# Query layout and slot order in a block attention kernel

**Trace summary.** One profiled execution on the slowest core, in us unless ns is written; L12 is line 12 of the kernel. 1 busy time (PEld: TensorE's weight loads), 2 busy tenths in 40 slices (PEclk: granted clock), 3 DMA queues, 4 the chain that ended last, 5 costly groups with the idle time before them and its releaser, 6 DMA issues. The chain is left out here.

```text
span 4325.4 us, 149851 instructions
## 1 busy us (share of the span) xinstructions
PE 4146.9 (96%) x56768; PEld 3173.9 (73%) x56768; DVE 2373.2 (55%) x4057; ACT 2747.9 (64%) x8055; POOL 1182.7 (27%) x1165
## 2 busy tenths in 40 slices
PE   7999999999999999999999997999999999999998
PEld 4666666666666666666666664999999999999997
DVE  4666666666666666666666665333333333333433
ACT  4777777777777777777777775444444444444443
POOL 2323323323233233233232322001222222222221
PEclk9999999999999999999999998999999999999999
DMA  4455555555555555555555555201022022022000
GB/s 151 134 140 137 144 140 135 150 132 143 139 138 142 141 138 147 139 136 147 139 138 140 138 139 144 117 0 78 19 97 116 0 116 116 0 116 102 15 39 40
DMA packets 737159, 485.15 MB, mean 112 GB/s; under 512 B 548842, under 2 KB 682730, under 8 KB 733164
## 3 DMA queue, kind: packets, MB, share of 16 engines
q1 hardware_dynamic: 736748, 478.67, 39.9%
HBM read 310.00 MB, written 168.57 MB: 111 GB/s over the span
## 5 line engine op out<-in xcount | busy, mean ns | idle before, releaser
L961 ACT ACTIVATE arena<-ps,gate_bias 128x128 f32<-128x128 f32 x1824 | 570.8, 364 | 864.9 <-PE ps L796 864.9
L883 ACT ACTIVATE arena<-ps,arena 128x196 f32<-128x196 f32 x2048 | 841.4, 423 | 379.1 <-PE ps L583 281.7
L796 PEld LDWEIGHTS ps<-arena 128*128 128x128 f32 x7296 | 862.3, 192 | 18.1 <-DVE arena L1182 1.8
L796 PE MATMUL ps<-arena 128*128 128x128 f32 x7296 | 863.8, 275 | 1.9 <-DVE arena L1182 1.6
L787 PE MATMUL ps<-arena 128*128 128x256 f32 x3648 | 840.1, 380 | 4.0 <-issue 4.0
L498 PE MATMUL ps<-arena 128*128 128x512 f32 x1536 | 764.2, 617 | 14.7 <-DVE arena L1027 11.4
L1036 DVE TENSOR_REDUCE arena<-ps 128x4 f32<-128x784 f32 x512 | 498.9, 974 | 462.1 <-PE ps L569 456.6
L787 PEld LDWEIGHTS ps<-arena 128*128 128x128 f32 x3648 | 671.7, 191 | 83.5 <-issue 4.4
L1281 POOL COPY arena<-arena 128x128 f32<-128x128 f32 x512 | 150.4, 294 | 1696.9 <-DVE arena L1042 1692.7
L1174 DVE TENSOR_TENSOR arena<-arena 128x256 f32<-128x256 f32 x304 | 129.3, 425 | 836.1 <-ACT arena L961 836.1
L873 ACT ACTIVATE arena<-arena 32x512 f32<-32x512 f32 x512 | 577.6, 1128 | 9.4
(11 more groups left out here) (73 smaller groups left out, 4286.5 us busy)
## 6 DMA issues: line engine op xcount, KB each, us to landing
arena<-v_scratch SPq DMA_DIRECT2D x1024, 98.0 KB
arena<-in_x SPq DMA_DIRECT2D x128, 512.0 KB, 4.5
arena<-k_scratch SPq DMA_DIRECT2D x256, 225.5 KB, 3.9
arena<-tn_scratch SPq DMA_DIRECT2D x9, 4096.0 KB, 21.4
k_scratch<-arena SPq DMA_DIRECT2D x64, 512.0 KB, 4.6
v_scratch<-arena SPq DMA_DIRECT2D x64, 512.0 KB, 4.5
t_scratch<-arena SPq DMA_DIRECT2D x256, 128.0 KB, 4.3
tn_scratch<-arena SPq DMA_DIRECT2D x256, 128.0 KB, 4.2
```

The lines of the kernel that those rows point to most:

```text
L796: last = mm(ps[:, 3 * (r // 2 % 2) + k, lo:lo + COLS], w_h[:, k, kt, P * m:P * m + P], prev[:, kt, :], start=False, stop=(m == G - 1 and k ...
L883: last = copy(probs[u % BUFS][:, s, :], ps[:, S_BANK + s // 2, 256 * (s % 2):256 * (s % 2) + KEYS], ACT.Exp, bias=nmx[u % BUFS][:, s:s + 1 ...
L961: last = nc.scalar.activation(gate[k][:, COLS * m:COLS * m + COLS], ps[:, 3 * (r // 2 % 2) + k, COLS * (G * (r % 2) + m):COLS * (G * (r % ...
```

**Starting point.**

| | before |
|---|---|
| median of 3 runs | 4328.86 us (4324.22 to 4331.85) |
| profiled execution, its own time | 4327.29 us |
| its span in the profile | 4325.4 us |
| TensorE matmuls busy, 100 to 2600 us | 2400.91 of 2500 us |
| ScalarE busy there | 1906.82 us |
| VectorE busy there | 1671.65 us |
| TensorE busy, 2950 to 4300 us (LSTM) | 1349.73 of 1350 us |
| granted TensorE clock over the span | 0.99 |

**Task.**

```python
q = einsum(wq, ln_c(x))            # 8 heads x 32, blocks of 8 x 8 queries
k, v = einsum(wkv, ln_c(x))        # windows of 14 x 14 keys around each block
attn = q * SCALE @ k + pos_bias(q) # height_rel and width_rel, by row and by column of the query in its block
attn = softmax(where(mask, min, attn))
x = x + w_out @ (attn @ v) + b_out
t = tokens(x); t = t + lstm(ln_t(t))
```

**Patch.** The 64 queries of a block pair's half are kept in `q_b` in the order (block, row, column) instead of (row, column, block), and the position terms in PSUM likewise. On TensorE, `turn_next` moves from the head of the slot to a place right in front of the scores, and `spread_next` and `weigh_next` work on slot u-3 instead of u-2. VectorE and ScalarE take their copies of the transposed probabilities later in the slot and those of the results one slot later; the end of the attention follows suit.

```diff
 # relate (TensorE)
-                qv = q_b[n[1] % 2].rearrange("p g (o r c x) -> p g o r c x", o=2, r=BLK, c=BLK)
+                qv = q_b[n[1] % 2].rearrange("p g (o x r c) -> p g o x r c", o=2, r=BLK, c=BLK)
...
-                          ps[:, (MISC_A, STAT_BANK)[pair], :].rearrange("p (g r c x) -> p g r c x", g=G, r=BLK, c=BLK))
+                          ps[:, (MISC_A, STAT_BANK)[pair], :].rearrange("p (g x r c) -> p g x r c", g=G, r=BLK, c=BLK))
...
-                        mm(rv[to, :, y, :, :], rely[dims, y, :], qv[dims, :, odd, y, :, :], start=(y == 0), stop=False,
+                        mm(rv[to, :, :, y, :], rely[dims, y, :], qv[dims, :, odd, :, y, :], start=(y == 0), stop=False,
...
-                        last = mm(rv[to, :, :, c, :], relx[dims, odd, c, :], qv[dims, :, odd, :, c, :], start=False,
+                        last = mm(rv[to, :, :, :, c], relx[dims, odd, c, :], qv[dims, :, odd, :, :, c], start=False,
 # spread_next, weigh_next alike
-                if u >= 2:
-                    weigh_values(n, u - 2)
+                if u >= 3:
+                    weigh_values(n, u - 3)
                 elif exists(row(n, -1)):
-                    weigh_values(row(n, -1), u + UNITS - 2)
+                    weigh_values(row(n, -1), u + UNITS - 3)
 # slots, each slot alike
-                turn_next(n, 1)
                 if exists(ahead):
                     keys(ahead, 0)
                     keys(ahead, 1, range(0, 1))
                 spread_next(n, 1)
+                turn_next(n, 1)
                 scores(n, 1)
                 weigh_next(n, 1)
 # place_queries (ScalarE); keep_queries writes q_b in the new order
-                     q_b[n[1] % 2][lo:lo + D, g, :].rearrange("p (o q x) -> p o x q", q=Q, o=2), ACT.Copy)\
+                     q_b[n[1] % 2][lo:lo + D, g, :].rearrange("p (o x q) -> p o x q", q=Q, o=2), ACT.Copy)\
 # step (ScalarE): keep_turned moves behind the copies of the projections and place_queries
-                    if u == 1 and exists(before):
-                        keep_wide(before, DUOS - 1)
-                    if u in (3, 5, 7):
-                        keep_wide(n, (u - 3) // 2)
+                    if u in (0, 2) and exists(before):
+                        keep_wide(before, 2 + u // 2)
+                    if u in (4, 6):
+                        keep_wide(n, (u - 4) // 2)
 # place_relative (VectorE)
-                       ps[lo:lo + D, (MISC_A, STAT_BANK)[a], :].rearrange("p (g q x) -> p g x q", g=G, x=NB // 2),
+                       ps[lo:lo + D, (MISC_A, STAT_BANK)[a], :].rearrange("p (g x q) -> p g x q", g=G, x=NB // 2),
 # step (VectorE): keep_turned moves to just before largest
-                    if u == 0 and exists(before):
-                        keep_result(before, 2)
...
+                    if u in (1, 3) and exists(before):
+                        keep_result(before, 2 + u // 2)
+                    if u in (5, 7):
+                        keep_result(n, (u - 5) // 2)
```

More of the change, by code:

```diff
@@ L636, in spread_next @@
             def spread_next(n, u):
-                if u >= 2:
-                    spread_sums(n, u - 2)
+                if u >= 3:
+                    spread_sums(n, u - 3)
                 elif exists(row(n, -1)):
-                    spread_sums(row(n, -1), u + UNITS - 2)
+                    spread_sums(row(n, -1), u + UNITS - 3)
             def weigh_next(n, u):
-                if u >= 2:
-                    weigh_values(n, u - 2)
+                if u >= 3:
+                    weigh_values(n, u - 3)
                 elif exists(row(n, -1)):
-                    weigh_values(row(n, -1), u + UNITS - 2)
+                    weigh_values(row(n, -1), u + UNITS - 3)
             def slots(n):
                 before, past, after, ahead, far = row(n, -1), row(n, -2), row(n, 1), row(n, 2), row(n, 3)
-                turn_next(n, 0)
                 if exists(after):
@@ L654, in slots @@
                 spread_next(n, 0)
+                turn_next(n, 0)
                 scores(n, 0)
                 weigh_next(n, 0)
-                turn_next(n, 1)
                 if exists(ahead):
@@ L662, in slots @@
                 spread_next(n, 1)
+                turn_next(n, 1)
                 scores(n, 1)
                 weigh_next(n, 1)
-                turn_next(n, 2)
                 if exists(ahead):
@@ L672, in slots @@
                 spread_next(n, 2)
+                turn_next(n, 2)
                 scores(n, 2)
                 weigh_next(n, 2)
-                turn_next(n, 3)
                 if exists(ahead):
@@ L682, in slots @@
                 spread_next(n, 3)
+                turn_next(n, 3)
                 scores(n, 3)
                 weigh_next(n, 3)
-                turn_next(n, 4)
                 if exists(ahead):
@@ L691, in slots @@
                 spread_next(n, 4)
+                turn_next(n, 4)
                 scores(n, 4)
                 weigh_next(n, 4)
-                turn_next(n, 5)
                 if exists(before):
@@ L702, in slots @@
                 spread_next(n, 5)
+                turn_next(n, 5)
                 scores(n, 5)
                 weigh_next(n, 5)
-                turn_next(n, 6)
                 if exists(far):
@@ L711, in slots @@
                 spread_next(n, 6)
+                turn_next(n, 6)
                 scores(n, 6)
                 weigh_next(n, 6)
-                turn_next(n, 7)
                 if exists(past):
@@ L720, in slots @@
                 spread_next(n, 7)
+                turn_next(n, 7)
                 scores(n, 7)
@@ L754, in _ @@
             end, past = (0, ROWS - 1), (0, ROWS - 2)
+            spread_sums(end, UNITS - 3)
             turn_probs(end, UNITS - 2)
+            weigh_values(end, UNITS - 3)
+            mean2(past)
             spread_sums(end, UNITS - 2)
+            turn_probs(end, UNITS - 1)
             weigh_values(end, UNITS - 2)
-            mean2(past)
-            turn_probs(end, UNITS - 1)
             spread_sums(end, UNITS - 1)
@@ L859, in keep_queries @@
                 for odd in range(2):
-                    last = copy(q_b[n[1] % 2][:, m, Q * 4 * odd:Q * 4 * odd + Q * 4].rearrange("p (r c x) -> p r c x", r=BLK, c=BLK),
-                                ps[:, (MISC_B, MISC_A)[m], :].rearrange("p (r x o c) -> p o r c x", r=BLK, o=2, c=BLK)[:, odd],
+                    last = copy(q_b[n[1] % 2][:, m, Q * 4 * odd:Q * 4 * odd + Q * 4].rearrange("p (x r c) -> p x r c", r=BLK, c=BLK),
+                                ps[:, (MISC_B, MISC_A)[m], :].rearrange("p (r x o c) -> p o x r c", r=BLK, o=2, c=BLK)[:, odd],
                                 ACT.Copy)
@@ L901, in step @@
                 for u in range(UNITS):
[L902 to L905, removed]
                     if exists(ahead):
@@ L917, in step @@
                             keep_queries(ahead, u - 6)
-                    if u == 1 and exists(before):
-                        keep_wide(before, DUOS - 1)
-                    if u in (3, 5, 7):
-                        keep_wide(n, (u - 3) // 2)
+                    if u >= 2:
+                        keep_turned(n, u - 2)
+                    elif exists(before):
+                        keep_turned(before, u + UNITS - 2)
+                    if u in (0, 2) and exists(before):
+                        keep_wide(before, 2 + u // 2)
+                    if u in (4, 6):
+                        keep_wide(n, (u - 4) // 2)
                     weigh(n, u)
@@ L947, in _ @@
             keep_turned(end, UNITS - 2)
+            keep_wide(end, DUOS - 2)
             keep_turned(end, UNITS - 1)
@@ L1066, in step @@
                 for u in range(UNITS):
-                    if u == 0 and exists(before):
-                        keep_result(before, 2)
                     if u == 1 and exists(after):
                         place_relative(after, range(1, 4))
[L1071 to L1075, removed]
+                    if u == 2 and exists(after):
+                        place_relative(after, range(5, 8))
+                    if u in (1, 3) and exists(before):
+                        keep_result(before, 2 + u // 2)
+                    if u in (5, 7):
+                        keep_result(n, (u - 5) // 2)
                     if u == 3 and exists(far):
                         centre1(far)
-                    if u in (4, 6):
-                        keep_result(n, (u - 4) // 2)
                     if u == 4 and exists(past):
@@ L1083, in step @@
                         residual(before, u - 5)
[L1084 to L1087, removed]
                     if u >= 1:
@@ L1127, in _ @@
             end, past = (0, ROWS - 1), (0, ROWS - 2)
-            keep_result(end, 2)
             keep_turned(end, UNITS - 2)
             invert_sums(end, UNITS - 1)
+            keep_result(end, 2)
             centre2(past)
```

**Outcome.** New time over old: 1.0284, so slower.

The changed kernel takes 4448.05 us (median of 4 runs, 4446.71 to 4452.71) against 4326.54 us of the kernel before beside it: a ratio of 1.0284, 95% interval 1.0268 to 1.0300, so 121.5 us slower. The profiled execution took 4452.71 us, its span is 4450.8 us.

What follows compares the result with a forecast made beforehand. The prediction took TensorE to bound the attention stage. It added 72 us of longer waits and 68 us for the strided column half to 4329 us, gave near 4465 us, and predicted 4460 us, range 4375 to 4550 us.

Steps and rivals of the forecast that it cites:

- main term: Slots 1 and 2: the projections' stops for VectorE's position copies grow from 0.27 to about 0.85 us, 72 us over 62 rows.
- The term that was mis-sized: Column half of the position terms on TensorE: strided single floats add some 1.1 us a row, 68 us; bounds nothing and 160.
- only time added to it or taken off it counts: Attention on TensorE: it waits for almost nothing in the steady rows, so only changes to its own time matter.
- argued from ScalarE: Column half: if stride costs TensorE per element what it costs ScalarE, 1127 against 607 ns, about a factor of two.
- The query copies on ScalarE: Eight query placements a row roughly halve, about 4 us a row, counted as nothing because TensorE does not wait for ScalarE.
- The third slot of distance: Attention slots: the longer distance takes away no wait the prediction could see; no time was counted.
- the transposes beside the scores: Attention, faster case only: transposes next to scores, both 64 rows high, save 0.1 us in each of 512 slots.
- The way to a faster kernel that the prediction named: Attention: position copies shorten from 2.13 to 1.5 us, strided stream free, transposes save; about 4280 us; chance of faster 0.08.

**Why the prediction was right.**

The forecast was 4460 us, from 4375 to 4550 us; the kernel took 4448.05 us, 121.5 us more than before. Its main term was right, one of its terms was counted at its full length where a third arrived, and one cost was missed, which made up for less than half of that error. The terms of the forecast add to 4469 us, not to the 4465 us it gives, and so to 21 us above the measurement; that the total came closer than its parts is luck.

**The main cause, as forecast.** The transposes of the probabilities used to keep TensorE busy for 0.58 us while VectorE copied position terms out of the banks that the next projections and means write. Moved behind those projections, they cover nothing. The prediction said that two stops a row would grow from 0.27 to 0.85 us, worth 72 us; they measure 0.85 us, and over the attention such stops went from 24.6 to 101.5 us, 77 us more. With the transposes put back at the head of slots 1 to 3 and the rest of the change kept, the kernel took 4345.40 us, a ratio of 1.0034 (1.0020 to 1.0048): about 103 of the 121.5 us are gone. With the slot order alone, on the old layout, it took 4423.11 us, a ratio of 1.0219 (1.0202 to 1.0236). So the slot order is the cause of some four fifths of the loss.

**The stop that was missed.** A third stop of 0.35 us came up in slot 3, 19 us in all: the second mean overwrites the bank of the first, which VectorE must have centred. The prediction did not follow that pair. It has the same origin, less TensorE work ahead of the mean; the step of VectorE that came to lie in front of the centring, 0.42 us, delays it too, but with the transposes back in slot 3 the stop was gone while that step stayed.

**The term that was mis-sized.** The prediction gave the strided column half of the position terms 1.1 us a row and put all of it, 68 us, on the end. The length was nearly right: 1.27 us a row became 2.22 us. But with the layout alone the kernel took 4351.23 us, a ratio of 1.0045 (1.0030 to 1.0059), 20 us. TensorE is not wholly bound by its products there: before, it makes short stops in the middle of groups of like products, 52.2 us over the attention, for which the trace names no engine that ends them. With the slower products they are 21.0 us. A product of 512 columns added to the kernel before, on the old layout, does the same: near 70 us of busy time, 21 us slower (1.0048, 1.0029 to 1.0067), stops of 19.6 us. The step that failed is "only time added to it or taken off it counts", read as if all of it counted. The stops fall by 31 and 33 us in these two runs.

The stops are waits for TensorE's own instructions to arrive. In the kernel before, the 65 of them between 100 and 2600 us lie multiples of 256 TensorE instructions apart, to within 4, and each ends 1.2 to 1.9 us after a 16 KB packet of instructions has landed. That slower products leave the next packet more time to arrive fits this; no run moved the packets, so it is not shown by a change. A smaller part of the missing time is the clock: in the same stretch the granted clock fell to the lower of its two levels, 1.2 GHz, eight times before, five times with the layout alone and four times with the added product. In most of these falls the granted clock was 0.83 over ten microseconds, as from 1130 to 1140 us before, a loss near 1.7 us each, so some 5 to 7 us in all (an estimate from these rows). With the added product some 10 us of the missing time are left that no row of the trace shows.

**Why the half became slow.** The prediction argued from ScalarE, where a copy that read every fourth float took 1127 ns against 607 ns. With the queries in the new order and the position terms in PSUM in the old one, the products that read single floats doubled (1.04 to 2.14 us, and 0.98 to 1.95 us). With the position terms alone in the new order, written as single floats 256 bytes apart, nothing changed: 1.0004 (0.9989 to 1.0018). So reading singly is the cost, and writing singly at that step costs nothing; the changed kernel's writes, 32 bytes apart, were not tried by themselves. The Trainium skill, page "SBUF — State Buffer", section "Door 1: The DMA port swizzle (why `[64,N]` ≈ `[32,N]`)", says that SBUF is read in lines of 16 bytes and that each access to a new line pays. The doubling agrees: products reading runs of four floats took 1.04 us, little more than the 0.98 us of those reading 32 adjacent floats, and single floats took 1.95 to 2.14 us. The same passage says that a non-contiguous PSUM pattern slows products significantly. Here the runs differ, with 0.98 us for the row half of the position terms whether it wrote 32 adjacent floats or single ones, and the measurement decides.

**What was rightly left out.** The query copies on ScalarE fell from 1127 to 624 ns, 258 us of busy time in that line over the run (577.6 to 319.4 us), and bought nothing that shows, as TensorE waited for ScalarE for only 12 us of the attention before. The third slot of distance, and the transposes beside the scores in the other five slots, bought nothing that shows either: the change with the transposes put back in slots 1 to 3, at 4345.40 us, is level with the layout alone, at 4351.23 us. The way to a faster kernel that the prediction named did not come: VectorE's position copies stayed at 688 ns with contiguous PSUM reads.

**What to carry to other kernels.**

Work that seems to lie anywhere on the limiting engine may be what covers another engine's latency. Before moving it, list the waits between its old and its new place, and for each find the instruction that starts the chain waited for: the wait grows where the move takes work out of the stretch between that start and the wait. Here three slots lost such work and cost near 100 us, and the other five cost nothing that shows. In slot 6 the transposes also moved from before a wait, for GpSimd, to behind it; but those of slot 5 moved in behind the product that starts that chain, and the wait stayed at 0.32 us (16.7 us over the attention before, 17.5 us after). And a product made longer costs its whole length only where its engine never stops: look first for the stops that can absorb it. Make a layout contiguous for the side that reads SBUF on the limiting engine, not for an engine with time to spare.

**What the runs showed of the hardware.**

- TensorE products of 64 columns that read float32 singly from SBUF, 32 or 256 bytes apart, took about twice as long as with runs of 16 bytes (1.04 against 2.02 and 2.14 us for a group of 64 records). Single-float PSUM writes 256 bytes apart cost nothing (1.04 us).
- VectorE read PSUM at a step of 16 bytes and contiguously at the same pace, 688 ns for 512 elements of 32 partitions, while ScalarE's SBUF read at the same step took 1127 ns against 624 ns.
- TensorE stopped for up to 1.7 us within groups of like products, 52.2 us over the attention before. They lay multiples of 256 of its instructions apart and ended 1.2 to 1.9 us after a 16 KB packet of instructions had landed. When products were slower, by stride or by an added product, the stops fell to between 5.4 and 24.3 us.
